# Value weights on another queue, their second half and the masks later in the order, two more fillers: attention and experts on eight cores

**Trace summary.** How to read it: one execution, slowest core, us unless ns; L and a number is a source line. 1 busy time by engine, 2 the same in 40 slices (tenths; PEclk the granted TensorE clock), 3 DMA queues, 4 the chain that set the end, 5 groups by cost and what they waited for, 6 DMA issues and landing times.

```text
span 190.5 us, 4143 instructions; the slowest of 8 cores (187.1 to 190.5 us)
## 1 busy us (share of the span) xinstructions
PE 179.3 (94%) x1481; PEld 138.8 (73%) x1481; DVE 135.8 (71%) x348; ACT 139.2 (73%) x305; POOL 115.6 (61%) x167
## 2 busy tenths in 40 slices
PE   6896899999989999999999999999999999988983
PEld 2574677876777778797897889878898767666761
DVE  3746999997757787786868769774494955765474
ACT  3555778976769988479897778898967978187640
POOL 8649608589988593302960786509960288889820
PEclk9997999999999999999999999999999999999999
DMA  5642999950001055122440513161222311110101
GB/s 142 135 169 67 382 178 286 214 186 28 14 28 45 28 165 158 67 75 94 120 160 0 151 59 97 31 191 29 83 64 105 107 36 43 45 28 15 31 14 55
DMA packets 9172, 18.69 MB, mean 98 GB/s; under 512 B 1728, under 2 KB 3680, under 8 KB 8896
## 3 DMA queue, kind: packets, MB, share of 16 engines
q1 hardware_dynamic: 7136, 14.93, 26.6%
q0 software_dynamic: 1296, 3.02, 5.5%
q10 hardware_dynamic: 720, 0.48, 0.8%
HBM read 11.87 MB, written 6.55 MB: 97 GB/s over the span
## 4 chain that ended last, share of the span: by engine, by line
PE 56%; POOL 22%; DVE 6%; issue 6%; DMA 5%; ACT 2%; SPq 1%; POOLq 0%; DVEq 0%; ACTq 0%
PE scores L683 13%; PE ring L694 12%; POOL probs L531 9%; PE o_ps L721 8%; POOL w_ring L562 6%; PE ring L790 6%; PE ring L803 5%; DMA w_raw<-wv 5%; POOL xs L546 3%; PE ring L777 3%; POOL probs L525 3%; DVE probs L1058 3%; PE scores L648 1%; PE scores L649 1%; PE scores L653 1%
## 5 line engine op out<-in xcount | busy, mean ns | idle before, releaser
L531 POOL TENSOR_SCALAR probs<-probs,row_inv 128x1024 f32<-128x1024 f32 (+3 forms) x64 | 49.1, 772 | 42.4 <-DVE row_inv L1063 40.6
L920 ACT ACTIVATE probs<-probs,neg_max 128x512 f32<-128x512 f32 (+3 forms) x64 | 52.4, 821 | 13.0 <-DVE neg_max L1058 13.0
L1058 DVE CUSTOM_DVE_ANT_0 probs<-scores,mask 128x256 f32<-128x256 f32 (+3 forms) x64 | 50.6, 820 | 15.0 <-PE scores L683 14.9
L694 PE MATMUL ring<-ident,probs 128*128 128x128 f32 x288 | 38.8, 276 | 1.6 <-POOL probs L531 1.3
L683 PE MATMUL scores<-k_parts,q_parts 64*128 64x512 f32 (+1 forms) x288 | 35.6, 377 | 3.6 <-DVE neg_max L1058 1.8
L694 PEld LDWEIGHTS ring<-ident,probs 128*128 128x128 f32 x288 | 32.0, 141 | 7.5 <-POOL probs L531 3.1
L721 PE MATMUL o_ps<-turned,v_all 128*64 128x256 f32 (+2 forms) x448 | 35.6, 308 | 0.0
L683 PEld LDWEIGHTS scores<-k_parts,q_parts 64*128 64x128 f32 x288 | 23.6, 187 | 12.2 <-DVE neg_max L1058 4.7
L721 PEld LDWEIGHTS o_ps<-turned,v_all 128*64 128x64 f32 x448 | 24.2, 137 | 11.2 <-issue 4.3
L1067 DVE COPY turned<-ring 128x512 f32<-128x512 f32 x37 | 24.9, 686 | 8.4 <-PE ring L694 7.9
L892 ACT ACTIVATE turned<-ring 128x512 f32<-128x512 f32 x35 | 19.7, 595 | 9.1 <-PE ring L694 9.0
(11 more groups left out here) (151 smaller groups left out, 272.9 us busy)
## 6 DMA issues: line engine op xcount, KB each, us to landing
w_ring<-w SPq DMA_DIRECT2D x7, 514.0 KB, 7.4
tokens<-xs SPq DMA_DIRECT2D x10, 256.0 KB, 3.5
xs<-w_ring SPq DMA_DIRECT2D x2, 1024.0 KB, 11.4
ys<-xn SPq DMA_DIRECT2D x7, 256.0 KB, 2.5
ys<-third_result SPq DMA_DIRECT2D x3, 256.0 KB, 4.2
xs<-w_ring SPq DMA_DIRECT2D x1, 640.0 KB, 14.7
w_raw<-wv SPq DMA_DIRECT2D x2, 256.0 KB, 9.8
w_raw<-wm SPq DMA_DIRECT2D x1, 512.0 KB, 5.9
```

The lines of the kernel that those rows point to most:

```text
L531: nc.gpsimd.tensor_scalar(at, at, inv, 1.0, ALU.mult, ALU.mult).then_inc(scaled, 1)
L694: last = nc.tensor.transpose(bank(*key)[:, b * P:(b + 1) * P], tile, ident[:, :])
L920: nc.scalar.activation(at, at, ACT.Exp, bias=neg_max[:, pair % 2, i:i + 1], scale=-1.0, accum_out=row_sum[:, pair % 2, i:i + 1]).then_inc( ...
L1058: nc.vector.tensor_tensor_reduce(probs_of(s, h), score_bank(s, h), masks[s % 2][:, T - width:T], -1.0, -2 * NEG, ALU.add, ALU.min, neg_max ...
```

**Old kernel.**

- median of 3 runs: 191.8 us (191.75 to 192.33)
- the profiled execution: 192.26 us
- span of its slowest core (core 4): 190.5 us
- spans of the eight cores: 187.1 to 190.5 us
- TensorE busy in the span: 179.3 us (94%)
- VectorE, ScalarE, GpSimd busy: 135.8, 139.2, 115.6 us
- mean DMA rate: 98 GB/s

**Reference program.**

```python
# x: (4, 1024, 128); 16 heads of 64; 31 routed experts and one shared, top 3
xn = layernorm(x)
q, k, v = (einsum('btc,chd->bhtd', xn, w) for w in (query_mat, key_mat, value_mat))
w = einsum('bhtd,bhzd->bhtz', q, k) * 64 ** 0.5
w = softmax(where(causal, w, -inf))
o = einsum('bhtz,bhzd->bhtd', w, v).transpose(0, 2, 1, 3).reshape(4, 1024, 1024)
attn = o @ linear_m1
shared = gelu(xn @ ws1 + bs1) @ ws2 + bs2
aff = softmax(xn @ Wr + br)
gates = top-3 values of aff, zero elsewhere
routed = sum over e of gates[..., e] * (gelu(xn @ We1[e] + Be1[e]) @ We2[e] + Be2[e])
out = x + attn + shared + routed + xn
```

**Patch.** Parts 2 and 3 of the weights (the value weights) are started by ScalarE behind its own small loads, and no longer by SyncE; parts 4 and 5 move up on SyncE's queue. On ScalarE the rounding of part 3 (`rw3`) goes behind the three high parts of pair 0. On VectorE the masks (`mk`) go behind the three low parts. GpSimd splits part 2 ahead of part 3. TensorE gets two fillers of 512 columns ahead of the router's matmuls. The rounding of part 2 stays where it was, ahead of the first high part. `PE_ORDER` is unchanged. The strings are cut to their first words here.

```diff
-ACT_ORDER = """rw3 hka.0 hkb.0 hq.0 eg ve13 ve12 x31.0
+ACT_ORDER = """hka.0 hkb.0 hq.0 rw3 eg ve13 ve12 x31.0
...
-DVE_ORDER = """mk lka.0 lkb.0 lq.0 gl sh m31.0 af
+DVE_ORDER = """lka.0 lkb.0 lq.0 mk gl sh m31.0 af
...
-POOL_ORDER = """ow lv3 lv2 rw4 lv4 rw5 lv5 z31.0
+POOL_ORDER = """ow lv2 lv3 rw4 lv4 rw5 lv5 z31.0
...
             sp.wait_ge(wr_zero, 2)
             sp.dma_start(wr_raw[:, 0:E], wr).then_inc(wr_in, DMA)
-            for n in range(2, len(WEIGHT_PARTS)):
+            for n in range(4, len(WEIGHT_PARTS)):
                 load_weights(sp, n)
...
                 if kind == "lg":
+                    keep_busy(2, BANK)
                     route()
...
             act.dma_start(other[:, :], other_bias).then_inc(other_in, DMA)
+            for n in range(2, 4):
+                load_weights(act, n)
```

More of the change, by code:

```diff
@@ L37 @@
 PE_ORDER = """ka.0 kb.0 q.0 lg s3.0 v13 v12 v7 v6 v0 s2.0 v1 v14 v11 s1.0 v9 v10 rk s0.0 ka.1 ov v15 kb.1 v4 v5 v8 v2 t5.0 v3 t0.0 t1.0 t3.0 q.1 t2.0 a0.0 t4.0 t8.0 s3.1 t7.0 t6.0 gt a2.0 a1.0 s2.1 a3.0 a6.0 a5.0 a7.0 s1.1 a4.0 a8.0 s0.1 kb.2 xt0 q.2 ka.2 t5.1 t0.1 t3.1 t1.1 t2.1 t4.1 up0 t8.1 s3.2 a0.1 a4.1 a1.1 a2.1 a5.1 s2.2 t7.1 t6.1 dn0 s0.2 s1.2 o.0 q.3 kb.3 xt1 xt2 ka.3 t2.2 t0.2 up1 t4.2 t5.2 a3.1 a6.1 a7.1 a8.1 t8.2 t3.2 t1.2 s3.3 xt3 up2 dn1 up3 t7.2 s2.3 t6.2 dn2 o.1 s0.3 s1.3 a0.2 a4.2 a3.2 a2.2 a1.2 a6.2 a5.2 a7.2 a8.2 xt4 kb.4 q.4 t5.3 t0.3 t1.3 ka.4 t8.3 t4.3 up4 t3.3 t2.3 s3.4 a0.3 a4.3 t6.3 dn3 s2.4 t7.3 xt5 o.2 dn4 s1.4 s0.4 a5.3 a1.3 a6.3 a2.3 a3.3 a7.3 a8.3 xt6 ka.5 t0.4 t1.4 xt7 q.5 t3.4 t2.4 t5.4 kb.5 t8.4 t4.4 up5 s3.5 up6 up7 dn5 s2.5 t6.4 t7.4 xt8 a0.4 a6.4 a1.4 a2.4 a3.4 a4.4 s0.5 s1.5 xt9 xt10 dn6 up8 ka.6 kb.6 a5.4 a7.4 a8.4 t0.5 o.3 t4.5 t2.5 q.6 xt11 t5.5 dn7 t1.5 dn8 t8.5 up9 t3.5 up10 s3.6 up11 t6.5 dn9 dn10 s2.6 t7.5 dn11 o.4 a0.5 a2.5 s0.6 s1.6 a1.5 a4.5 a3.5 a6.5 a5.5 ka.7 kb.7 t3.6 t0.6 q.7 t4.6 t5.6 a7.5 a8.5 t8.6 t1.6 t2.6 s3.7 a0.6 a3.6 a1.6 s2.7 o.5 a5.6 t6.6 t7.6 s0.7 s1.7 a6.6 a4.6 a2.6 a7.6 a8.6 t0.7 t5.7 t2.7 t3.7 t1.7 o.6 t4.7 a0.7 a1.7 a4.7 a2.7 a3.7 a5.7 t6.7 t7.7 t8.7 a6.7 a7.7 a8.7 tc o.7"""
-ACT_ORDER = """rw3 hka.0 hkb.0 hq.0 eg ve13 ve12 x31.0 ve7 ve0 ve6 x30.0 ve1 ve14 ve11 x21.0 ve9 x20.0 ve10 x10.0 x11.0 ve15 hkb.1 ve4 ve5 x1.0 ve8 ve2 e5.0 ve3 x0.0 e0.0 hka.1 hq.1 wr e4.0 x31.1 x30.1 e7.0 x21.1 ge x20.1 x11.1 c.0 x10.1 hq.2 hkb.2 e0.1 hka.2 e1.1 e2.1 e4.1 x0.1 x1.1 g0 x30.2 x31.2 x20.2 x21.2 e7.1 x1.2 x0.2 x11.2 hq.3 xe2 hka.3 hkb.3 x10.2 g1 e8.2 c.1 g2 ye1 g3 x31.3 x30.3 x21.3 x20.3 x10.3 x1.3 x11.3 c.2 x0.3 hkb.4 hq.4 e5.3 e0.3 hka.4 e8.3 e4.3 g4 x31.4 e7.3 x30.4 x20.4 x21.4 x10.4 x11.4 ye4 x0.4 hka.5 x1.4 xe7 hq.5 e2.4 c.3 hkb.5 e8.4 g5 g6 g7 x31.5 x30.5 x21.5 x20.5 xe8 xe9 x10.5 x0.5 x1.5 x11.5 g8 e0.5 hka.6 e4.5 c.4 xe11 hkb.6 ye7 hq.6 ye8 g9 e3.5 g10 g11 x30.6 x31.6 ye11 x20.6 x21.6 x1.6 x11.6 e7.5 x10.6 hka.7 e3.6 x0.6 hkb.7 hq.7 e4.6 e5.6 c.5 x30.7 x31.7 e2.6 x20.7 x21.7 e6.6 e7.6 x11.7 x0.7 x10.7 c.6 e5.7 e2.7 e3.7 e1.7 e4.7 x1.7 e6.7 e7.7 e8.7 c.7"""
@@ L39 @@
-DVE_ORDER = """mk lka.0 lkb.0 lq.0 gl sh m31.0 af m30.0 ch m21.0 m20.0 ci i3.0 m11.0 m10.0 of i2.0 og pl m1.0 i1.0 pm m0.0 lkb.1 i0.0 e1.0 e3.0 lq.1 lka.1 e8.0 e2.0 m31.1 m30.1 e6.0 i3.1 m21.1 m20.1 m10.1 i2.1 m11.1 m0.1 m1.1 w.0 xe0 i1.1 e5.1 e3.1 lq.2 lkb.2 lka.2 i0.1 e8.1 m30.2 m31.2 m20.2 m21.2 i3.2 e6.1 i2.2 m0.2 m1.2 m11.2 m10.2 ye0 i0.2 d.0 xe1 e2.2 e0.2 i1.2 e4.2 lq.3 lkb.3 e5.2 lka.3 e3.2 e1.2 m30.3 xe3 m31.3 w.1 e7.2 m20.3 m21.3 m0.3 e6.2 i3.3 m10.3 i2.3 m1.3 m11.3 ye2 d.1 i1.3 w.2 xe4 lkb.4 lq.4 e1.3 i0.3 lka.4 e3.3 e2.3 m31.4 m30.4 ye3 e6.3 m21.4 m20.4 d.2 i3.4 m11.4 i2.4 m0.4 xe5 m10.4 m1.4 xe6 e0.4 i1.4 e1.4 lka.5 e3.4 e5.4 lq.5 lkb.5 e4.4 i0.4 w.3 m31.5 m30.5 ye5 e6.4 m21.5 m20.5 e7.4 i3.5 i2.5 m10.5 m1.5 m0.5 m11.5 i0.5 i1.5 ye6 xe10 d.3 e2.5 lka.6 e5.5 w.4 e1.5 lq.6 e8.5 lkb.6 m30.6 m31.6 e6.5 ye9 ye10 m20.6 i3.6 m21.6 i2.6 m1.6 m11.6 m0.6 m10.6 i1.6 d.4 e0.6 i0.6 lq.7 lkb.7 lka.7 w.5 e1.6 m30.7 m31.7 e8.6 i3.7 m20.7 m21.7 i2.7 m0.7 m11.7 d.5 m10.7 i1.7 e0.7 w.6 m1.7 i0.7 d.6 cm w.7 ac d.7"""
@@ L40 @@
-POOL_ORDER = """ow lv3 lv2 rw4 lv4 rw5 lv5 z31.0 z30.0 z20.0 z21.0 z11.0 z10.0 st0 st1 z0.0 z1.0 st2 wl st3 rs st4 z30.1 z31.1 st5 z21.1 z20.1 st6 st7 z10.1 z11.1 st8 st9 z0.1 z1.1 st10 st11 z30.2 z31.2 z21.2 z20.2 z11.2 z10.2 z1.2 z0.2 z31.3 z30.3 z20.3 z21.3 z10.3 z11.3 gd0 z1.3 z0.3 gd1 gd2 z30.4 z31.4 z20.4 z21.4 gd3 gd4 z10.4 z11.4 gd5 z1.4 gd6 z0.4 z30.5 gd7 z31.5 z21.5 z20.5 gd8 z10.5 z11.5 gd9 z0.5 z1.5 gd10 z31.6 z30.6 z21.6 gb0 z20.6 gb1 gb2 z10.6 z11.6 gb3 gb4 gb5 z1.6 z0.6 gb6 gb7 z30.7 gb8 z31.7 z20.7 z21.7 gb9 z11.7 z10.7 gb10 gb11 z0.7 z1.7"""
+ACT_ORDER = """hka.0 hkb.0 hq.0 rw3 eg ve13 ve12 x31.0 ve7 ve0 ve6 x30.0 ve1 ve14 ve11 x21.0 ve9 x20.0 ve10 x10.0 x11.0 ve15 hkb.1 ve4 ve5 x1.0 ve8 ve2 e5.0 ve3 x0.0 e0.0 hka.1 hq.1 wr e4.0 x31.1 x30.1 e7.0 x21.1 ge x20.1 x11.1 c.0 x10.1 hq.2 hkb.2 e0.1 hka.2 e1.1 e2.1 e4.1 x0.1 x1.1 g0 x30.2 x31.2 x20.2 x21.2 e7.1 x1.2 x0.2 x11.2 hq.3 xe2 hka.3 hkb.3 x10.2 g1 e8.2 c.1 g2 ye1 g3 x31.3 x30.3 x21.3 x20.3 x10.3 x1.3 x11.3 c.2 x0.3 hkb.4 hq.4 e5.3 e0.3 hka.4 e8.3 e4.3 g4 x31.4 e7.3 x30.4 x20.4 x21.4 x10.4 x11.4 ye4 x0.4 hka.5 x1.4 xe7 hq.5 e2.4 c.3 hkb.5 e8.4 g5 g6 g7 x31.5 x30.5 x21.5 x20.5 xe8 xe9 x10.5 x0.5 x1.5 x11.5 g8 e0.5 hka.6 e4.5 c.4 xe11 hkb.6 ye7 hq.6 ye8 g9 e3.5 g10 g11 x30.6 x31.6 ye11 x20.6 x21.6 x1.6 x11.6 e7.5 x10.6 hka.7 e3.6 x0.6 hkb.7 hq.7 e4.6 e5.6 c.5 x30.7 x31.7 e2.6 x20.7 x21.7 e6.6 e7.6 x11.7 x0.7 x10.7 c.6 e5.7 e2.7 e3.7 e1.7 e4.7 x1.7 e6.7 e7.7 e8.7 c.7"""
@@ new lines @@
+DVE_ORDER = """lka.0 lkb.0 lq.0 mk gl sh m31.0 af m30.0 ch m21.0 m20.0 ci i3.0 m11.0 m10.0 of i2.0 og pl m1.0 i1.0 pm m0.0 lkb.1 i0.0 e1.0 e3.0 lq.1 lka.1 e8.0 e2.0 m31.1 m30.1 e6.0 i3.1 m21.1 m20.1 m10.1 i2.1 m11.1 m0.1 m1.1 w.0 xe0 i1.1 e5.1 e3.1 lq.2 lkb.2 lka.2 i0.1 e8.1 m30.2 m31.2 m20.2 m21.2 i3.2 e6.1 i2.2 m0.2 m1.2 m11.2 m10.2 ye0 i0.2 d.0 xe1 e2.2 e0.2 i1.2 e4.2 lq.3 lkb.3 e5.2 lka.3 e3.2 e1.2 m30.3 xe3 m31.3 w.1 e7.2 m20.3 m21.3 m0.3 e6.2 i3.3 m10.3 i2.3 m1.3 m11.3 ye2 d.1 i1.3 w.2 xe4 lkb.4 lq.4 e1.3 i0.3 lka.4 e3.3 e2.3 m31.4 m30.4 ye3 e6.3 m21.4 m20.4 d.2 i3.4 m11.4 i2.4 m0.4 xe5 m10.4 m1.4 xe6 e0.4 i1.4 e1.4 lka.5 e3.4 e5.4 lq.5 lkb.5 e4.4 i0.4 w.3 m31.5 m30.5 ye5 e6.4 m21.5 m20.5 e7.4 i3.5 i2.5 m10.5 m1.5 m0.5 m11.5 i0.5 i1.5 ye6 xe10 d.3 e2.5 lka.6 e5.5 w.4 e1.5 lq.6 e8.5 lkb.6 m30.6 m31.6 e6.5 ye9 ye10 m20.6 i3.6 m21.6 i2.6 m1.6 m11.6 m0.6 m10.6 i1.6 d.4 e0.6 i0.6 lq.7 lkb.7 lka.7 w.5 e1.6 m30.7 m31.7 e8.6 i3.7 m20.7 m21.7 i2.7 m0.7 m11.7 d.5 m10.7 i1.7 e0.7 w.6 m1.7 i0.7 d.6 cm w.7 ac d.7"""
@@ new lines @@
+POOL_ORDER = """ow lv2 lv3 rw4 lv4 rw5 lv5 z31.0 z30.0 z20.0 z21.0 z11.0 z10.0 st0 st1 z0.0 z1.0 st2 wl st3 rs st4 z30.1 z31.1 st5 z21.1 z20.1 st6 st7 z10.1 z11.1 st8 st9 z0.1 z1.1 st10 st11 z30.2 z31.2 z21.2 z20.2 z11.2 z10.2 z1.2 z0.2 z31.3 z30.3 z20.3 z21.3 z10.3 z11.3 gd0 z1.3 z0.3 gd1 gd2 z30.4 z31.4 z20.4 z21.4 gd3 gd4 z10.4 z11.4 gd5 z1.4 gd6 z0.4 z30.5 gd7 z31.5 z21.5 z20.5 gd8 z10.5 z11.5 gd9 z0.5 z1.5 gd10 z31.6 z30.6 z21.6 gb0 z20.6 gb1 gb2 z10.6 z11.6 gb3 gb4 gb5 z1.6 z0.6 gb6 gb7 z30.7 gb8 z31.7 z20.7 z21.7 gb9 z11.7 z10.7 gb10 gb11 z0.7 z1.7"""
```

**Forecast.** Early bound on the slowest core: ScalarE rounds both value-weight halves before the key part. Removing 1.1 us, with 0.4 us taken back by transfers, was summed to 0.6 to 0.7 us; forecast 191.1 us, 190.0 to 192.5.

**Effect.** Change in run time: +2.3%.

The changed kernel takes 196.31 us (median of 4 runs, 195.95 to 197.02), the kernel before took 192.01 us beside it (191.75 to 192.33). The ratio is 1.0228, with a 95% interval of 1.0192 to 1.0263: 4.3 us slower. The profiled execution took 197.02 us; the span of its slowest core, core 7, is 195.3 us, and the cores span 190.3 to 195.3 us, where they spanned 187.1 to 190.5 before.

What follows compares the result with a forecast made beforehand.

Steps and rivals of the forecast that it cites:

- some 0.9 us together: VectorE, behind the query part: the moved masks, two tiles in 0.61 us and a small step before them, cost some 0.9 us.
- VectorE's wait of 1.43 us: VectorE's wait for scores before its first maximum, slowest core; the moved masks were to fit into its 1.43 us.
- The order of the transfers: Value weights compete with keys and queries on the other queue; first half expected at about 12, taking 0.4 us back.
- the strongest way to be slower: Two large transfers finish first, first half lands near 13.9, ScalarE starts the key part 1.1 us later; kernel 192.8 us.
- The wait that was to be removed: ScalarE before the key part: second half's rounding and landing go, 1.1 us; on core 7 only one rounding, 0.57 us.
- The clock and the fillers: TensorE's 0.63 clock at first scores may hold as idle time shrinks; fillers add about 0.4 us ahead of the router.
- The second half and GpSimd: Second half split about 1 us later, still before its first use; GpSimd's later weights slip as much, into slack.
- From the first scores to the end: TensorE is nearly always busy after the first scores, so 0.6 to 0.7 us earlier there reaches the end almost whole.

**Why the prediction was wrong.**

**The outcome.** A gain of 0.6 to 0.7 us was forecast, with 190.0 to 192.5 us as the range. The kernel became 4.3 us slower, 196.31 us. The main cause is the move of the causal masks (a small step on `key_at` and two tiles) on VectorE to behind the first low parts: with that move alone the kernel before goes from 191.75 to 195.43 us, and with that move alone undone in the changed kernel it takes 192.0 us. In their new place the masks and the steps behind them run beside GpSimd's rounding and splitting of the large weights, and the held VectorE instructions end 0.09 to 0.15 us behind an end of GpSimd's (slowest core). With GpSimd held back during those steps, and VectorE's order unchanged, the two masks took 0.62 us and not 3.09, and the kernel took 193.85 us.

**The step that failed: "some 0.9 us together", the masks fitted into VectorE's wait of 1.43 us.** The sum took nothing off for them. They took 1.10 + 3.09 = 4.2 us, and pushed the router's subtraction into the next split, 2.23 us and not 0.3, on six of the eight cores. The price was read from the one core of the kernel before on which GpSimd was idle at that moment. The same trace held two warnings. On the other seven cores the masks took 1.3 to 2.0 us, beside GpSimd's copies or splits. And on the slowest core the router's product (`aff`, 128x128) took 2.15 us, ending at 22.27, just behind a split of GpSimd that ended at 22.13; on four other cores it took 0.29 us. Timeline of the kernel before, slowest core:

```profile
20.00 2.13 POOL L510 TENSOR_TENSOR w_low<-w_raw,w_high 128x896 fp32r<-128x896 f32 x1
20.12 2.15 DVE L1132 TENSOR_TENSOR aff<-gates,exp_inv 128x128 f32<-128x128 f32 x1
```

An instruction whose time jumps from 0.29 to 2.2 us between cores has something it waits for inside its busy time, and the slot to which the masks were moved was almost filled by GpSimd (busy 3.92 us of the 4 from 14 to 18 us, slowest core, before the change).

The Trainium skill, "SBUF — State Buffer", section "Who interferes with whom", has the rule: VectorE and GpSimd share a pair of ports under an exclusive lock, `tensor_scalar` can take it in its two-port modes, and a VectorE instruction with two inputs in SBUF contends with GpSimd's reads; "Issue order, not op shape, decides who blocks." The traces agree: masks (`tensor_scalar`) 3.09 against 0.62 us, the subtraction (two inputs in SBUF) 2.23 against 0.29, while the key parts' subtraction, with one input in PSUM, kept its 0.65 us beside a split. The runs show these durations and that VectorE's ends follow GpSimd's; the ports themselves show in no run.

**The order of the transfers.** The prediction expected the first half of the value weights at about 12 us on the slowest core, and took 0.4 us off the gain for it. The direction was right and the size too small: its rounding started at 11.76 to 13.76 us on the eight cores, a mean of 12.58 against 11.04 before, and the first key part at a mean of 13.12 us, against 12.22 before, although one rounding had gone from its path. On the slowest core came what the prediction named as the strongest way to be slower. Keys and queries, issued at 2.16 and 2.63 us, landed at about 11.9 and 13.5 us, the first half at 13.76 (13.9 was named for that case), and the key part started at 14.30 against 13.33, so 1.0 us later (1.1 was named). With the new queue alone the kernel took 193.36 us, 1.6 us more. But this way to be slower was priced at 192.8 us, and it isn't what made 196.31: with the second half's rounding moved and the fillers there too, it was mostly paid back (192.0 us with the masks alone put back).

The Trainium skill, "DMA: Bandwidth & Descriptors", section "Issuing engines are not separate DMA queues", says that transfers from different engines end on the same 16 DMA engines and interleave. By that rule the value weights share them with the 896 KB that moved ahead on the other queue, and the trace agrees: the value weights landed 9.9 us after their issue (8.1 before), the 448 KB of keys 8.5 us (9.1 before) and the 448 KB of queries 9.7 us, as before; all means over the eight cores.

**The wait that was to be removed.** The prediction took 1.1 us off on the slowest core and 0.57 us on core 7, for a rounding that no longer stands ahead of the key part. Without the masks' move the rest of the change took 192.0 us beside 191.75, and the key part started at a mean of 12.80 us, 0.58 us later than before: the later landings ate more than the gain. And ScalarE was the limit there only on the slowest core. On the other seven cores of the kernel before, VectorE's first low key part started 0.03 to 0.04 us behind the end of the masks, and 0.8 to 1.6 us behind the start of the key part; 0.6 us were enough with the masks moved away. Timeline of VectorE, kernel before, core 2, where ScalarE's key part started at 11.98:

```profile
12.00 1.30 DVE L1246 TENSOR_SCALAR mask<-key_at,row_at_p 128x256 bf16<-128x256 f32 x2
13.34 1.29 DVE L1051 TENSOR_TENSOR k_parts<-scores,k_parts 128x512 fp32r<-128x512 f32 x2
```

So with the masks at the front an earlier key part would have brought little on these seven cores, and a later one cost little: in the kernel with the masks put back the scores started only 0.26 us later than before (15.66 against 15.40, means). Why the ratio of that kernel is a little above 1 (1.0024, 1.0002 to 1.0047) stays open.

**The clock and the fillers.** That TensorE's clock might hold through the first scores came true on the slowest core: a granted clock of 1.00 from 10 to 18 us, where it was 0.63 during them. Over all cores, the twelve matmuls of the first scores took 2.4 to 2.7 us on four of the eight before and 1.65 us on the others; in the changed kernel they took 1.65 us on seven and 2.9 on one. With the masks put back they took a mean of 1.73 us, against 2.14 before, and so VectorE's first row maximum started 0.15 us earlier than before (17.46 against 17.61), though the scores had started later. In the changed kernel it brought nothing, since VectorE wasn't ready for the scores. Whether the fillers or the later rounding holds the clock was not tested apart. The two fillers took 0.60 us ahead of the router on the slowest core (0.4 in the prediction). The later idle stretch brought the low clock back, a mean of 0.76 from 24 to 31 us on the slowest core.

**The second half and GpSimd.** The prediction had the second half of the value weights split about 1 us later. Its split started a mean of 2.2 us later (15.27 against 13.05), since it is now the last of the two. It still ended at 17.73 us on the slowest core, ahead of the first value product at 18.44, as forecast. GpSimd's rounding of the next part started a mean of 0.95 us later than before; with the masks put back that delay did little harm (192.0 us). But that work is what the moved masks met.

**From the first scores to the end.** The claim that a shift at the start reaches the end almost whole held, to the loss. Cores 1 and 3 of the changed kernel, on which the subtraction got ahead of GpSimd, started the first row maximum at 20.31 and 20.49 us and span 190.3 and 190.6 us; the other six started it at 21.97 to 23.97 and span 192.9 to 195.3.

**What to carry to other kernels.**

Before an instruction of VectorE is moved, look at what GpSimd does in the slot it is moved to. An idle wait of VectorE isn't free room for every instruction, if GpSimd is busy there. The ones that were held here are the `tensor_scalar` steps of the masks and the `tensor_tensor` steps with both inputs in SBUF: each can cost the rest of GpSimd's instruction, here 1 to 2 us for a step of 0.3. Read the price of a step from all cores; where it varies by more than a few per cent, find what it waits for before using any of the numbers.

**What the runs showed of the hardware.**

- Beside instructions of GpSimd that follow each other at once, VectorE got one instruction in for each of GpSimd's. In the changed kernel the two masks, 0.3 us each alone, spread over a rounding of 0.93 us and a split of 2.10 us. The key parts' subtraction with one input in PSUM (0.65 us), the reduction (0.29 us) and, in the kernel before, the row maximum (1.23 us) kept their times beside GpSimd.
- Equal starts can go either way. On core 1 of the changed kernel the subtraction started at 20.10 and the split at 20.09: here VectorE took 0.29 us, and the split 2.27 instead of 2.09. On core 7 they started at 21.82 and 21.81: VectorE took 2.23.
- On the slowest core of the changed kernel ScalarE issued its first four transfers in 0.40 to 0.46 us each; the two of 256 KB behind them took 2.02 us together. Neither size nor place explains this: on five other cores the same two took 0.93 to 0.94 us together, and one of the first four has 256 KB too. What differs stays open. This held ScalarE's first table load from 2.67 back to 4.72 us. Timeline of the kernel after, slowest core:

```profile
2.67 2.02 ACTq L404 DMA_DIRECT2D w_raw<-wv  x2
...
4.72 1.28 ACT L953 ACT_TABLE_LOAD   x1 [4.72 <-issue]
...
6.65 0.30 ACT L876 ACTIVATE std<-moments,eps 128x4 f32<-128x4 f32 x1 [0.43 <-DVE moments L1024]
```

It cost nothing on this core, because the first function then still waited 0.43 us for the moments. On every core of both kernels that function started 1.38 to 1.39 us behind VectorE's first statistics.
